# A decoder's four attention stages, from separate f16 parts per head to masked float32 queries, four units in four row groups

**Trace summary.** How to read it: one execution, slowest core, us unless ns; L and a number is a source line. 1 busy time by engine, 2 the same in 40 slices (tenths; PEclk the granted TensorE clock), 3 DMA queues, 4 the chain that set the end, 5 groups by cost and what they waited for, 6 DMA issues and landing times. The chain is left out here.

```text
span 3534.7 us, 83306 instructions
## 1 busy us (share of the span) xinstructions
PE 2854.2 (81%) x29872; PEld 1912.7 (54%) x29874; DVE 1809.0 (51%) x5047; ACT 1775.1 (50%) x3101; POOL 922.8 (26%) x1133
## 2 busy tenths in 40 slices
PE   7999998999998843475566499999969999997343
PEld 4666665677776633343334256666636666665332
DVE  3466664555555772054445366666534444444622
ACT  2344443455553339543333167767726565664261
POOL 1011111111112420167777544444410000000004
PEclk6799998899996875588888699999959898997556
DMA  2000000000001100133333300000000000002113
GB/s 70 2 1 0 0 0 22 7 6 5 5 2 49 38 24 1 40 58 63 54 63 54 64 2 1 0 0 0 1 22 5 6 7 5 6 4 78 33 30 91
DMA packets 119353, 81.28 MB, mean 23 GB/s; under 512 B 31531, under 2 KB 107571, under 8 KB 118963
## 3 DMA queue, kind: packets, MB, share of 16 engines
q1 hardware_dynamic: 93811, 58.47, 5.7%
q0 software_dynamic: 25344, 20.01, 4.3%
HBM read 51.08 MB, written 31.57 MB: 23 GB/s over the span
## 5 line engine op out<-in xcount | busy, mean ns | idle before, releaser
L407 DVE TENSOR_REDUCE A_row_max<-A_ps_s 128x4 bf16<-128x512 f32 (+1 forms) x1024 | 597.9, 584 | 951.8 <-PE A_ps_s L547 883.1
L295 ACT ACTIVATE A_probs<-A_ps_st 128x512 f32<-128x512 f32 (+1 forms) x1024 | 610.0, 596 | 909.0 <-PE A_ps_st L509 903.6
L525 PE MATMUL A_ps_o<-A_probs,A_v_ones 128*32 128x128 f32 (+1 forms) x8192 | 456.7, 295 | 8.5 <-issue 7.4
L505 PEld LDWEIGHTS A_ps_st<-minus_identb,A_row_max 128*128 128x128 bf16 (+1 forms) x4096 | 360.0, 115 | 134.7 <-issue 71.2
L509 PE MATMUL A_ps_st<-A_q_parts,A_k_parts 32*128 32x128 f16 (+1 forms) x4096 | 429.7, 226 | 0.0
L505 PE MATMUL A_ps_st<-minus_identb,A_row_max 128*128 128x128 bf16 (+1 forms) x4096 | 416.4, 227 | 12.3 <-issue 12.3
L262 POOL TENSOR_TENSOR A_rstd<-A_var_eps,minus_half 128x1 f32<-128x1 f32 x256 | 149.0, 582 | 975.6 <-DVE A_var_eps L469 974.8
L547 PE MATMUL A_ps_s<-A_k_parts,A_q_parts 32*128 32x128 f16 (+1 forms) x4096 | 372.7, 212 | 3.5 <-DVE A_k_parts L451 1.6
L547 PEld LDWEIGHTS A_ps_s<-A_k_parts,A_q_parts 32*128 32x128 f16 x4096 | 213.5, 95 | 206.6 <-issue 173.3
L509 PEld LDWEIGHTS A_ps_st<-A_q_parts,A_k_parts 32*128 32x128 f16 (+1 forms) x4096 | 256.3, 105 | 103.6 <-issue 14.2
L1523 POOL DMA_INDIRECT acc<-M_experts_res,M_experts_to_now x144 | 234.7, 1630 | 133.9 <-issue 81.6
(11 more groups left out here) (237 smaller groups left out, 5267.7 us busy)
## 6 DMA issues: line engine op xcount, KB each, us to landing
table<-M_h SPq DMA_DIRECT2D x32, 256.0 KB, 2.4
A_cT<-in_ctxT SPq DMA_DIRECT2D x32, 154.0 KB, 2.2
acc<-x SPq DMA_DIRECT2D x4, 1024.0 KB, 4.5
M_experts_w_in<-in_M_wg SPq DMA_DIRECT2D x16, 256.0 KB, 2.7
M_experts_w_in<-in_M_wu SPq DMA_DIRECT2D x16, 256.0 KB, 3.0
M_experts_w_out<-in_M_wd SPq DMA_DIRECT2D x16, 256.0 KB, 3.8
acc<-x SPq DMA_DIRECT2D x1, 4096.0 KB, 14.1
M_experts_rows<-table,M_experts_from_now POOLq DMA_INDIRECT x144, 2.6
```

The costliest lines, as they stand in the source:

```text
L295: nc.scalar.activation(probs[0:nk, j, :], ps_st[0:nk, j % 2, :], ACT.Exp, scale=scale).then_inc(exp_done, 1)
L407: nc.vector.tensor_reduce(row_max[:, j, :], ps_s[:, j % 2, 0:4 * nk].rearrange("p (g k) -> p g k", g=4), AX.X, ALU.max).then_inc(max_done, 1)
L505: mm(bank[:, g * P:(g + 1) * P], row_max[:, j, g:g + 1].to_broadcast([P, nk]), c.minus_identb[:], start=first, stop=False, skip_group_chec ...
L525: ins = mm(ps_o[32 * g:32 * g + VW, j * P:(j + 1) * P], v_ones[0:nk, par, r, 4 * j + g, :], probs[0:nk, j, g * P:(g + 1) * P], start=True, ...
```

**Timings so far.**

| stretch | TensorE busy | VectorE | ScalarE | GpSimd | granted clock |
|---|---|---|---|---|---|
| whole span | 81% | 51% | 50% | 26% | |
| 200 to 400 us (A0) | 199.32 of 200 us | 128.80 | 98.92 | 25.04 | 1.00 |
| 800 to 1000 us (A1) | 200.00 | 114.86 | 102.02 | 27.68 | 1.00 |
| 2200 to 2400 us (A2) | 198.31 | 130.64 | 140.34 | 90.37 | 1.00 |
| 2800 to 3000 us (A3) | 192.15 | 88.69 | 121.29 | 10.99 | 0.86 |

**Computes.**

```python
def _L0_attn_ref(x, Wq, bq, Wk, bk, Wv, bv, Wo, bo):      # self, biased (stage A0)
    q = (x @ Wq.T + bq).reshape(B, S, H, HD).transpose(0, 2, 1, 3)
    k = (x @ Wk.T + bk).reshape(B, S, H, HD).transpose(0, 2, 1, 3)
    v = (x @ Wv.T + bv).reshape(B, S, H, HD).transpose(0, 2, 1, 3)
    scores = jnp.einsum('bhsd,bhtd->bhst', q, k) / jnp.sqrt(jnp.float32(HD))
    probs = jax.nn.softmax(scores, axis=-1)
    out = jnp.einsum('bhst,bhtd->bhsd', probs, v)
    return out.transpose(0, 2, 1, 3).reshape(B, S, D) @ Wo.T + bo
```

**Change tried.** One step of each engine's program is now a sequence instead of a unit. The spreading matmuls and the low f16 halves are gone. GpSimd makes, for each of the four heads of a unit, a copy of the queries (float32) and of the keys (f16) in which the rows of the other heads are zero; it also does the normalization of x in A0, A1 and A3. The scores with queries on the partitions are then one f16 matmul of 512 (or 308) columns for a unit, two units in a row. The scores with keys on the partitions are one float32 matmul of 512 columns for a unit, issued for the four units of a sequence behind each other, each with 32 rows in its own row group and into its own PSUM bank. The maxima still go in by four bf16 matmuls of 128 columns for each unit. Two heads share a 32-column quarter of the values product, so the raw outputs are 256 columns and two transposes instead of 512 and four. In A2 the mask is added by a bf16 matmul of 512 columns in place of a ScalarE copy; in A3 half of the bias copies go to VectorE. Scores and projections share two PSUM banks in turn.

```diff
+CYCLES = 8
+AGGR_AT, HT_AT, K_AT, Q_AT, V_AT = 1, 6, 7, 8, 9
+S01_AT, S23_AT, ST_AT, END_AT, BO_AT = 10, 11, 12, 13, 14
+SLOT = [4 * (2 * reg + i) + g for reg in range(2) for g in range(4) for i in range(2)]
+VW = 82
...
-q_hi = sb("q_hi", [P, 512], F16)
-q_lo = sb("q_lo", [P, 512], F16)
-k_hi = sb("k_hi", [P, 512], F16)
-k_lo = sb("k_lo", [P, 512], F16)
-rope_a = sb("rope_a", [P, 2, 512], F32) if rope else None
-rope_b = sb("rope_b", [P, 2, 512], F32) if rope else None
-q_parts = sb("q_parts", [P, 2, 4, GB * P], F16)
-k_parts = sb("k_parts", [P, 2, 4, cols], F16)
-v_ones = sb("v_ones", [P, 2, GB, H, VW], F32)
-row_max = sb("row_max", [P, 4, 4], BF16)
+q_all = sb("q_all", [P, GB * P], F32)
+k_all = sb("k_all", [P, 2, cols], F32)
+q_hi = sb("q_hi", [P, 2, GB * P], F16)
+q_by_head = sb("q_by_head", [P, 2, GB, 4, P], F32)
+k_by_head = sb("k_by_head", [P, 2, GB, 4, nk], F16)
+rope_b = sb("rope_b", [P, 2, GB * P], F32) if rope else None
+v_ones = sb("v_ones", [P, 2, GB, 8, VW], F32)
+row_max = sb("row_max", [P, 8, 4], BF16)
 probs = sb("probs", [P, 4, 512], F32)
-outT_raw = sb("outT_raw", [P, 2, 512], F32)
+outT_raw = sb("outT_raw", [P, 2 * P], F32)
...
-ps_s = a.ps(f"{name}_ps_s", [P, 2, 512])
-ps_st = a.ps(f"{name}_ps_st", [P, 2, 512])
-ps_a = a.ps(f"{name}_ps_a", [P, 2, 512])
+maskb = sb("maskb", [P, P], BF16) if causal else None
+ps_r = a.ps(f"{name}_ps_r", [P, 2, 512])
...
+def turn_bank(k, unit):
+    order = {2: 0, 3: 1, 0: 2, 1: 3, 4: 4, 5: 5}[unit]
+    wide = [1 if rope and (c0 - at) % GB == 0 else 0 for c0 in range(k) for at in (Q_AT, K_AT)]
+    return (5 * k + sum(wide) + order) % 2
...
+nc.gpsimd.tensor_tensor(h[:], c.x[:, bass.ds(GB * g, GB), :], over(mean_var[:, GB * par:GB * par + GB, 0]),
+                        ALU.subtract).then_inc(h_centred, 1)
+eng.wait_ge(h_centred, g + 1)
+nc.gpsimd.tensor_tensor(h[:], h[:], over(rstd[:, par, :]), ALU.mult).then_inc(h_done, GB)
...
+nc.gpsimd.tensor_copy(q_hi[:, par, :], q_all[:]).then_inc(q_hi_done, 1)
...
+for e in heads:
+    nc.gpsimd.tensor_scalar(q_by_head[:, par, :, e, :], q_all[:].rearrange("p (r t) -> p r t", r=GB),
+                            c.of_head[:, e:e + 1], None, ALU.mult).then_inc(q_by_head_done, 1)
...
+nc.gpsimd.tensor_scalar(k_by_head[:, par, :, e, :],
+                        k_all[:, par, :].rearrange("p (r t) -> p r t", r=GB),
+                        c.of_head[:, e:e + 1], None, ALU.mult).then_inc(k_by_head_done, 1)
...
+exponent(i, k, 0)
+exponent(i, k, 1)
+exponent(i, k, 2)
+if valid(b := seq(i, k, END_AT), B):
+    act.wait_ge(outT_made, b + 1)
+    nc.scalar.activation(outT[:], ps_c[:, 256:384], ACT.Copy).then_inc(outT_done, 1)
+exponent(i, k, 3)
+if rel and valid(b := seq(i, k, S23_AT), B):
+    place_bias(act, 4 * b + 2, 2, 1)
+    place_bias(act, 4 * b + 3, 3, 1)
+if valid(b := seq(i, k, ST_AT), B):
+    act.wait_ge(pv_made, b + 1)
+    nc.scalar.activation(outT_raw[:], ps_o[:, 0:2 * P], ACT.Copy).then_inc(raw_done, 1)
...
+row_maxima(4 * b + 2, 4 * ((k - S23_AT) % 2) + 2, turn_bank(k, 2))
...
+row_maxima(4 * b + 3, 4 * ((k - S23_AT) % 2) + 3, turn_bank(k, 3))
...
+row_maxima(4 * f, 4 * ((k - S01_AT) % 2), turn_bank(k, 0))
...
+row_maxima(4 * f + 1, 4 * ((k - S01_AT) % 2) + 1, turn_bank(k, 1))
...
+def scores_k_first(i, k):
+    b = seq(i, k, ST_AT)
+    if valid(b, B):
+        g, par, r = 2 * i + (k - ST_AT) // GB, ((k - ST_AT) // GB) % 2, (k - ST_AT) % GB
+        if r == 0:
+            pe.wait_ge(q_by_head_done, 4 * g + 4)
+        for j in range(4):
+            rows = slice(32 * j, 32 * j + 32)
+            mm(ps_st[0:nk, j, :], k_all[rows, par, r * nk:(r + 1) * nk],
+               q_by_head[rows, par, r].rearrange("p e t -> p (e t)"), start=False, stop=True,
+               skip_group_check=True).then_inc(st_made, 1)
+def scores(i, k, at, units):
+    b = seq(i, k, at)
+    if valid(b, B):
+        g, par, r = 2 * i + (k - at) // GB, ((k - at) // GB) % 2, (k - at) % GB
+        if r == 0 and units[0] == 0:
+            pe.wait_ge(q_hi_done, g + 1)
+            pe.wait_ge(k_by_head_done, 4 * g + 4)
+        for j in units:
+            bank = turn_bank(k, j)
+            n = 4 * b + j
+            if j == 2:
+                pe.wait_ge(max_done, 4 * b + 2)
+            if j == 3 or (rope and j == 2):
+                projected(i, k - 1)
+            if j < 2 and (not isinstance(b, int) or b >= 1):
+                pe.wait_ge(max_done, n - 1)
+            elif j < 2:
+                projected(i, k - 1)
+            if causal:
+                mm(ps_r[:, bank, :], c.minus_identb[:],
+                   maskb[:].rearrange("p (e t) -> p e t", e=1).to_broadcast([P, 4, P]), start=True, stop=False,
+                   skip_group_check=True)
+            if rel:
+                mm(ps_r[:, bank, 0:4 * nk], c.turnb[:], w["bias"][:, j, :], start=True, stop=False,
+                   skip_group_check=True)
+        for j in units:
+            rows = slice(32 * j, 32 * j + 32)
+            fresh = not (causal or rel)
+            mm(ps_r[:, turn_bank(k, j), 0:4 * nk], q_hi[rows, par, r * P:(r + 1) * P],
+               k_by_head[rows, par, r].rearrange("p e t -> p (e t)"), start=fresh, stop=True,
+               skip_group_check=True).then_inc(s_made, 1)
+def less_maxima(i, k, units):
+    b = seq(i, k, S23_AT)
+    if valid(b, B):
+        pe.wait_ge(max_done, 4 * b + units[-1] + 1)
+        if rel:
+            side = units[0] // 2
+            pe.wait_ge(bias_put[side], 2 * b + 2)
+        elif not isinstance(b, int) or b >= 1:
+            pe.wait_ge(exp_done, 4 * b - 4 + units[-1] + 1)
+        for j in units:
+            m = 4 * ((k - S23_AT) % 2) + j
+            for e in range(4):
+                mm(ps_st[0:nk, j, e * P:(e + 1) * P], row_max[:, m, e:e + 1].to_broadcast([P, nk]),
+                   c.minus_identb[:], start=e == 0 and not rel, stop=False, skip_group_check=True)
+def values(i, k, units):
+    b = seq(i, k, ST_AT)
+    if valid(b, B):
+        g, par, r = 2 * i + (k - ST_AT) // GB, ((k - ST_AT) // GB) % 2, (k - ST_AT) % GB
+        if units[0] == 0:
+            if r == 0:
+                pe.wait_ge(v_done, g + 1)
+            if not isinstance(b, int) or b >= 1:
+                pe.wait_ge(raw_done, b)
+        for j in units:
+            pe.wait_ge(probs_done, 4 * b + j + 1)
+            for e in range(4):
+                s = j % 2
+                ins = mm(ps_o[32 * e:32 * e + 32, (j // 2) * P:(j // 2 + 1) * P],
+                         v_ones[0:nk, par, r, 4 * (j // 2) + e, 32 * s:32 * s + 32],
+                         probs[0:nk, j, e * P:(e + 1) * P], start=s == 0, stop=s == 1, skip_group_check=True)
+        if units[-1] == 3:
+            ins.then_inc(pv_made, 1)
...
+def project(i, k):
+    bank, second = turn_bank(k, 4), turn_bank(k, 5)
+    b = seq(i, k, S01_AT)
+    def ring_free(units):
+        projected(i, k - 1)
+        if valid(b, B):
+            pe.wait_ge(max_done, 4 * b + units)
...
+end = seq(i, k, END_AT)
+scores_k_first(i, k)
+scores(i, k, S23_AT, (2, 3))
+if valid(end, B):
+    pe.wait_ge(raw_done, end + 1)
+    if not isinstance(end, int) or end >= 1:
+        pe.wait_ge(x_done, end)
+    for reg in range(2):
+        ins = nc.tensor.transpose(ps_c[:, reg * P:(reg + 1) * P], outT_raw[:, reg * P:(reg + 1) * P],
+                                  c.ident[:])
+less_maxima(i, k, (0, 1))
+values(i, k, (0, 1))
+if valid(end, B):
+    pe.wait_ge(tok_done, end + 1)
+    nc.tensor.transpose(ps_c[:, 256:384], out_tok[:], c.ident[:]).then_inc(outT_made, 1)
+scores(i, k, S01_AT, (0, 1))
+if valid(end, B):
+    pe.wait_ge(outT_done, end + 1)
+    mm(ps_c[:, 384:512], outT[:], w["wo"][:], start=True, stop=True).then_inc(proj_made, 1)
+values(i, k, (2, 3))
+project(i, k)
+less_maxima(i, k, (2, 3))
...
+of_head = (r[:, None] % 32 // HD == np.arange(4)[None, :]).astype(np.float32)
...
```

More of the change, by code:

```diff
@@ L93, in attention, with seq, grp @@
     cols = GB * nk
[L94 to L97, removed]
+    n_bodies = -(-(B + BO_AT) // CYCLES)
+    pool_norm = not causal
+    FIRST, LAST = 2, 8
+    def seq(i, k, at):
+        return CYCLES * i + k - at
+    def grp(i, k, at):
+        return (k - at) % GB == 0, 2 * i + (k - at) // GB, ((k - at) // GB) % 2
     with ExitStack() as stack:
@@ L195, in place_values @@
[L195 to L213, removed]
+        tok_made, recip_done, tok_done = sem("tok_made"), sem("recip_done"), sem("tok_done")
@@ new lines, in attention, with normalize @@
+        outT_made, outT_done = sem("outT_made"), sem("outT_done")
+        proj_made, x_done, bo_done = sem("proj_made"), sem("x_done"), sem("bo_done")
+        v_to = lambda par: v_ones[:, par].rearrange("p r w (i z) -> p (r w) i z", i=2)
+        def turn_bank(k, unit):
+            order = {2: 0, 3: 1, 0: 2, 1: 3, 4: 4, 5: 5}[unit]
+            wide = [1 if rope and (c0 - at) % GB == 0 else 0 for c0 in range(k) for at in (Q_AT, K_AT)]
+            return (5 * k + sum(wide) + order) % 2
+        def normalize(eng, i, k):
```

(224 more changed lines are left out.)

492 lines of the change are left out of this document (103 added, 389 removed).

**Predicted.** TensorE was taken to bound the attention stages; gains of 64 x (1.0 + 1.0 + 0.3 + 1.2) = 225 us, plus about 30 from less start-up, gave 3270 us, with a range of 3060 to 3560.

**Effect.** The edit cost 1.7% of the run time.

The changed kernel takes 3569.5 us (3561.9 to 3581.6, 4 runs) against 3529.4 us for the kernel before in the same comparison: a ratio of 1.017, 95% interval 1.009 to 1.025. It is slower by 1.7%, and the interval does not exclude a little more than 2%; 3270 us had been forecast. Four stages hide behind that number.

| stage | before, us | after, us | difference | forecast |
|---|---|---|---|---|
| A0 | 12.9 to 584.3: 571.4 | 12.6 to 455.0: 442.4 | -129 | -64 |
| A1 | 586.2 to 1101.9: 515.7 | 460.2 to 902.1: 441.9 | -74 | -64 |
| A2 | 2002.6 to 2576.2: 573.6 | 1802.9 to 2502.2: 699.3 | +126 | -19 |
| A3 | 2600.4 to 3234.7: 634.3 | 2526.5 to 3260.0: 733.5 | +99 | -77 |

A forecast was written before the change was run, and what follows sets the result against it.

The forecast's parts named there:

- TensorE bounds the stages and the work gets cheaper: Attention stages A0, A1, A2: time is the sum of TensorE's issue slots, a sequence falling from 8.0 to 7.0 us.
- 7.0 us a sequence from 8.0: Attention stages: TensorE's slots of a sequence come to 6.35 us, plus 0.6 of waits, against 8.0 before.
- The second scores: Float32 scores of a sequence: 0.86 us if four row groups overlap fully, taken as 1.4, against 1.28 before (+0.1).
- Waits were put at 0.6 a sequence: TensorE's waits in the new order, maxima through two shared banks and exponentials ahead of values: 0.6 us a sequence.
- The named danger: Float32 scores do not overlap: 3.4 us a sequence, about 3780 us in all; slower by any way had chance 0.14.
- The 30 us put on less start-up: Whole kernel: about 30 us saved by less start-up, added to the 225 us from the four stages.
- GpSimd's new work fits in its idle time: GpSimd: some 11 new passes of 512 columns per four sequences fit in its idle time.
- The A2 term: A2: four mask matmuls add about 0.85 us and leave little, a gain of 0.3 us a sequence.
- In A3 VectorE takes bias copies, and I keep the gain at 1.2: A3: with bias copies on VectorE, a sequence gains 1.2 us.
- a fall of the clock: Where TensorE waits more, the granted clock is low, 0.68 in the experts; would eat most of the gain.

**Why the prediction was wrong: TensorE's work priced, two waits and a clock left out.**

**Main cause.** In the second layer TensorE waits for two side engines, and in its cross-attention (A3) the low clock that goes with the wait costs more than the wait. In A3, VectorE copied the bias behind two row maxima, TensorE waited 2.3 us a sequence and its granted clock was 0.75 of 2.4 GHz (2800 to 3000 us), where it had been 0.86 before the change. With those copies put first and nothing else changed, A3 fell from 733.5 to 497.0 us and the kernel from 3569.5 to 3328.4 us. In the self-attention ahead of it (A2), masked copies of 1.56 us stood between GpSimd's causal selects, and TensorE waited 1.9 us a sequence for them; with the copies on ScalarE and VectorE, A2 fell from 699.3 to 556.9 us and the kernel to 3435.8 us. With both, it took 3186.7 us, 9.3% (8.9 to 9.7) less than the kernel before. So TensorE's work is cheaper after the change, and the place of new work on two side engines cost more than that gave.

**TensorE bounds the stages and the work gets cheaper: right in the first layer, and under-sized in A0.** The forecast was 7.0 us a sequence from 8.0. The first self-attention, A0, measured 6.7 (200 us for 30 sequences). The second scores were put at 1.4 us because two passes of a unit were thought to stand behind each other; they took 0.97 for all four units. That difference of 0.4 is about what A0 gained beyond the forecast. Waits were put at 0.6 a sequence, and in A0 TensorE was idle for 19.5 of 200 us, 0.65 a sequence. The named danger, no overlap and 3.4 us, did not come. The 30 us put on less start-up were 22: from the first statistics to the first addition to x the four stages took 216.6 us before and 194.5 after. The Trainium skill, page "TensorEngine Tiling (Array Packing)", section "Restrictions and Gotchas", says that different row tiles write to different PSUM banks; the kernel does so, and the 0.97 us agree with tiles that run side by side.

**"GpSimd's new work fits in its idle time": the step that failed in A2.** The passes were counted, 11 for four sequences, and neither priced nor placed, and the term for waits stayed at 0.6 us a sequence. Eight of them took 1.56 us each in A0 and A2, 12.5 us for four sequences. In A0, which has no select, the copies feed only later sequences, and with GpSimd busy for 139 of 200 us TensorE waited for ScalarE's exponentials (18.1 us) and not for GpSimd. In A2 the selects are on the path from exponential to values, and each that finds a copy ahead of it waits for up to 1.56 us; GpSimd was busy only 124 of 200 us when TensorE waited 1.9 us a sequence for it. The load fitted, the latency did not. The same copies took 0.48 us on VectorE (queries) and 0.72 on ScalarE (keys). The Trainium skill, page "GPSIMD Engine Reference", section "Engine selection", sends elementwise multiplication of a tile to VectorE. The 1.56 against 0.48 us agree with the choice but not with the size: the page puts GpSimd at about twice the time for operations with two inputs and "roughly line-rate" for one, and this multiplication of one tile by a column took 3.3 times as long. The A2 term itself, a gain of 0.3 us a sequence or 19 us with the mask matmuls paid for, came out once that was out of the way, in a kernel whose copies run elsewhere: 556.9 us against 573.6 before, 17 less, with a wait of 0.5 us a sequence.

**"In A3 VectorE takes bias copies, and I keep the gain at 1.2": the step that failed in A3.** Nothing was put on the copies' place in VectorE's order, and the term for waits stayed at 0.6 us a sequence where 2.3 were measured. VectorE was busy only 73 of 200 us, so its load was no obstacle. Put first, the copies started as soon as the exponential of the sequence ahead ended; as the change had them they came behind two maxima, a reciprocal, statistics and a product. With the order put right A3 took 137 us less than before the change, where 77 had been forecast: the gain of 1.2 us a sequence was too small and not too large. Part of the surplus can be clock, which was 0.86 in A3 before and 1.00 then.

**The clock was named and left out of the sum.** The forecast said that a fall of the clock would eat most of the gain, and gave it no term. Matmuls that nobody reads, 16 a sequence put into A3's wait, raised the clock of a stretch of 200 us from 0.75 to 1.00 and cut A3 by 157 us while adding work. So of the 236 us that the right order saves in A3, some 157 are clock at the least. The other 79 fit the wait, which that order shortened by 1.3 us in each of 64 sequences, 83 us by estimate. In A2 the same trick took the clock to 1.00 and saved 20 us of 142: the faster matmuls met a longer wait, 1.2 us idle behind 1.7 us of filler in each sequence in place of 1.9 us idle. There the chain through GpSimd held most of the time, at either clock. The Trainium skill, page "TensorE: Matmul & The Clock Gate", section "What's actually happening", says "the default state is throttled, and activity releases the throttle"; both filled kernels agree, 0.75 to 1.00 and 0.89 to 1.00.

**Open.** How much of A2's loss is clock and how much wait is only bounded, since the filler is work of its own. Moving A2's copies took both load and order off GpSimd, and no run parts the two. That A0 and A1 stay at or near the full clock with TensorE idle for about a tenth was seen and not taken apart; nor was the 0.86 of A3 before the change, where TensorE had matmuls in flight for 192 of 200 us, against 173 of 200 at 1.00 with the copies first, so idle time alone does not account for the clock.

**What to carry to other kernels.**

Price each new instruction on a side engine and then ask what stands behind it in that engine's fixed order: VectorE at a busy share of 36% and GpSimd at 62% both kept TensorE waiting here. Where TensorE will wait more after a change than before it, work the sum out at both levels of the clock: in A3 a wait of 2.3 us a sequence came with a loss of at least 2.5 us more by the clock (157 us over 64 sequences). And put what releases the next matmul first in its engine's program, as the bias copies showed.

**What the runs showed of the hardware.**

- Eight float32 instructions of 512 columns, in four row groups and four PSUM banks, took 0.97 us to the next start; in the kernel before, two in one full-height group took 0.86 us. Four products for the price of little more than one.
- A multiplication of 128x512 float32 by a column of 128x1 took 1.56 us on GpSimd, whether it wrote float32 or f16, where a plain cast of the same size took 0.61 us and a causal select 0.63 to 0.64. The same multiplication took 0.48 us on VectorE and 0.72 on ScalarE.
- In A3, a wait of 2.2 to 2.3 us a sequence went with a mean clock of 0.71 to 0.72 over nearly the whole stage in three kernels, a wait of 1.0 us with 0.97 and 0.95 in the two with the bias copies first, and 16 unread matmuls put into the longer wait with 0.98.
